# Two chunks of the next main stage are issued inside the mixing and the spectrum's transposes, and the forward w transform runs in two rounds

**Profiler page.** The page is one execution under the profiler, slowest core; times in us unless marked ns, Lnnn a source line. Parts: engine busy times, 40 slices in busy tenths (PEclk is TensorE's granted clock), DMA queues, the critical chain, the costliest instruction groups (busy, mean ns, idle before and its releaser), DMA issues. The chain is left out here.

```text
span 964.3 us, 23120 instructions; the slowest of 8 cores (956.0 to 964.3 us)
## 1 busy us (share of the span) xinstructions
PE 859.9 (89%) x9683; PEld 594.7 (62%) x9683; DVE 515.2 (53%) x1120; ACT 493.7 (51%) x763; POOL 276.5 (29%) x203
## 2 busy tenths in 40 slices
PE   5798999999999999999999999999899993997866
PEld 3485777777877767877768877767222221564644
DVE  5756566856656856646856656747100101475535
ACT  0743755554754654753754764636588881151102
POOL 1701005653603661701681701707000002300010
PEclk9999999899999999999999999999799997999899
DMA  5004006104004203103402202500000000000000
GB/s 167 1 2 99 2 3 162 36 2 99 2 3 105 95 2 77 25 2 65 135 2 51 51 2 52 196 2 1 1 1 1 6 1 20 8 1 0 1 1 6
DMA packets 30263, 35.91 MB, mean 37 GB/s; under 512 B 27280, under 2 KB 27536, under 8 KB 28240
## 3 DMA queue, kind: packets, MB, share of 16 engines
q1 hardware_dynamic: 29708, 33.97, 13.4%
q0 software_dynamic: 384, 0.39, 0.2%
q10 hardware_dynamic: 68, 0.07, 0.0%
HBM read 24.59 MB, written 9.83 MB: 36 GB/s over the span
## 5 line engine op out<-in xcount | busy, mean ns | idle before, releaser
L871 ACT ACTIVATE h<-tp,consts 128x512 f32<-128x512 f32 x160 | 138.1, 870 | 76.7 <-PE tp L462 75.5
L896 POOL TENSOR_TENSOR rstd<-var,mhalf 128x16 f32<-128x16 f32 x48 | 139.9, 2914 | 6.4
L831 DVE TENSOR_REDUCE ssum<-sq 128x16 f32<-128x512 f32 x128 | 86.5, 681 | 56.0 <-ACT sq L860 55.6
L462 PE MATMUL tp<-consts,xn 128*128 128x128 f32 x640 | 105.5, 289 | 9.0 <-DVE xn L801 3.5
L462 PEld LDWEIGHTS tp<-consts,xn 128*128 128x128 f32 x640 | 69.9, 142 | 62.6 <-issue 41.9
L449 PE MATMUL main<-convw,h 128*128 128x128 f32 x768 | 105.5, 281 | 0.0
L860 ACT ACTIVATE sq<-main 128x512 f32<-128x512 f32 x96 | 57.3, 597 | 93.2 <-PE main L433 80.7
L449 PEld LDWEIGHTS main<-convw,h 128*128 128x128 f32 x768 | 94.0, 193 | 10.6 <-issue 10.6
L720 POOL TENSOR_SCALAR t_w<-t_w 128x1152 f32<-128x1152 f32 x8 | 25.0, 3128 | 248.0 <-DVE t_w L651 248.0
L433 PE MATMUL main<-zq,consts 64*128 64x256 f32 x384 | 87.5, 429 | 3.6 <-DVE xn L822 2.8
L399 PE MATMUL aux<-consts,yd 96*32 96x128 f32 x2048 | 70.8, 280 | 11.0 <-DVE zq L651 5.0
(11 more groups left out here) (268 smaller groups left out, 1502.1 us busy)
## 6 DMA issues: line engine op xcount, KB each, us to landing
mixw<-in_tok_mix SPq DMA_DIRECT2D x4, 2304.0 KB, 14.6
y_scratch<-t_w SPq DMA_DIRECT2D x64, 144.0 KB, 3.2
yd<-y_scratch SPq DMA_DIRECT2D x8, 1152.0 KB, 7.7
mixw<-in_block_consts SPq DMA_DIRECT2D x1, 3441.5 KB, 16.5
yd<-in_x SPq DMA_DIRECT2D x2, 384.0 KB, 7.2
consts<-in_tok_consts SPq DMA_DIRECT2D x1, 488.5 KB, 5.5
xs<-in_tok_raw SPq DMA_DIRECT2D x1, 368.5 KB, 3.1
gat<-tok,rows POOLq DMA_INDIRECT x12, 2.4
```

Source lines behind the costliest of these rows:

```text
L462: mm = pe.transpose(tp[0 if turns else d % 2][:, 128 * i:128 * i + 128], xn[:, d % 2, 128 * i:128 * i + 128], ident[:, :])
L831: dve.tensor_reduce(ssum[:, c % 4, :], sq[:, c % 2, :].rearrange("p (n c) -> p n c", c=CH), AX.X, ALU.add).then_inc(red_done, 1)
L871: act.activation(out, in_, fn, bias=gb[:, 1, stage:stage + 1] if l is None else gb[:, 1, bass.ds(stage, 1)], scale=gb[:, 0, stage:stage + ...
L896: pool.tensor_tensor(rstd[:, c % 4, :], var[:, c % 4, :], mhalf[:, :], ALU.pow).then_inc(rstd_done, 2)
```

**Timings so far.**

| what | value |
| --- | --- |
| median of 3 runs | 965.55 us (965.38 to 966.02) |
| the profiled execution | 966.17 us, span of its slowest core 964.3 us |
| TensorE matmul busy | 859.9 us (89% of the span) |
| VectorE busy | 515.2 us (53%) |
| ScalarE busy | 493.7 us (51%) |
| GpSimd busy | 276.5 us (29%) |
| mean granted TensorE clock, cores | 0.967 to 0.975 |
| load of mixing weights | 4 loads of 2304 KB, 14.6 us each to landing |

**Reference program.**

```python
def spectral_conv(x, w1, w2):                      # 4 layers, M1 = M2 = 12, 32 channels, 64x64 images
    x_ft = jnp.fft.rfft2(x)
    out_ft = out_ft.at[:, :, :M1, :M2].set(jnp.einsum('bixy,ioxy->boxy', x_ft[:, :, :M1, :M2], w1))
    out_ft = out_ft.at[:, :, -M1:, :M2].set(jnp.einsum('bixy,ioxy->boxy', x_ft[:, :, -M1:, :M2], w2))
    return jnp.fft.irfft2(out_ft, s=(h, w))
...
h = layer_norm(x @ fc0_w + fc0_b, ln0_g, ln0_b)
for i in range(LAYERS):
    x1 = spectral_conv(h, w1[i], w2[i])
    x2 = einsum('bchw,oc->bohw', h, conv_w[i]) + conv_b[i]
    h = layer_norm(x1 + x2, ln_g[i], ln_b[i])
    if i < LAYERS - 1:
        h = gelu(h)
h = gelu(h @ fc1_w + fc1_b); h = gelu(h @ fc2_w + fc2_b); h = h @ fc3_w + fc3_b
```

**Patch.** The body of a main chunk becomes `pe_chunk`, and `pe_forward` gets a parameter `then` that names the main stage behind it. Chunk 0 of that stage is issued ahead of the fifth of the six mixing groups, chunk 1 ahead of the last of the three transposes of the spectrum, in the seven transforms that a convolution stage directly follows; the main stage then starts at chunk 2 (the last unit of the last stage still starts at chunk 0). In the w transform the order wave 0, wave 1, turn 0, wave 2, turn 1, wave 3, turn 2, turn 3 becomes wave 0, wave 1, turn 0, turn 1, wave 2, wave 3, turn 2, turn 3, and the turns take the banks `aux` and `tp` by turns. The waits of the sync engine ahead of the weight loads go from the first to the third chunk.

```diff
--- before.py
+++ after.py
@@ -403,6 +403,42 @@
 
         AUX_AT = {0: 2, 2: 1, 4: 0}
         EARLY_ROWS = (0, 2)
+        AHEAD = 2
+
+        def pe_half(pe, s, u, l, c, v):
+
+            m, n = base_of(s, u, l)
+            fwd = (l + 1) * UNITS + u if l is not None else LAYERS * UNITS
+            if v == 0:
+                if c in (4, 5):
+                    pe_spec_free(pe, fwd, (c - 4,))
+                if c in AUX_AT:
+                    for j in range(2):
+                        pe.wait_ge(aux_free[j], n - AUX_AT[c])
+                pe.wait_ge(main_free, after(m, c, 6))
+            else:
+
+                pe.wait_ge(half_done, m - UNITS * NCH + c + 1)
+            z0 = (c % 2 * (S // 2) + c // 2 * 4) * 2 * CH
+            rows = slice(64 * v, 64 * v + 64)
+            mm = pe.matmul(wide[c % 6].rearrange("p (q v) -> p q v", v=2)[:, :, v], inv_w[rows, :], zq[rows, z0:z0 + 8 * CH],
+                           start=(v == 0), stop=(v == 1), skip_group_check=True)
+            mm.then_inc(half_done if v == 0 else main_full, 1)
+
+        def pe_chunk(pe, s, u, l, c):
+
+            layer = l if l is not None else s - 1
+            if c == 0:
+                for j in range(2):
+                    pe.wait_ge(inv_free[j], inv_of(u, layer) + AX_C)
+                pe_half(pe, s, u, l, 0, 0)
+            for i in range(4):
+                pe.matmul(wide[c % 6][:, 128 * i:128 * i + 128], h[:, (u * S + 4 * c + i) * 128:(u * S + 4 * c + i) * 128 + 128],
+                          convw[:, layer, :] if l is None else convw[:, bass.ds(layer, 1), :], start=False, stop=False,
+                          skip_group_check=True)
+            pe_half(pe, s, u, l, c, 1)
+            if c + 1 < NCH:
+                pe_half(pe, s, u, l, c + 1, 0)
 
         def pe_main(pe, s, u, l, nxt):
 
@@ -410,48 +446,18 @@
 
 
             m, n = base_of(s, u, l)
-            layer = l if l is not None else s - 1
             turns = l is not None
             fwd = (l + 1) * UNITS + u if turns else LAYERS * UNITS
-            if s > 0:
-                for j in range(2):
-                    pe.wait_ge(inv_free[j], inv_of(u, layer) + AX_C)
-            def half(c, v):
-
-                if v == 0:
-                    if c in (4, 5):
-                        pe_spec_free(pe, fwd, (c - 4,))
-                    if c in AUX_AT:
-                        for j in range(2):
-                            pe.wait_ge(aux_free[j], n - AUX_AT[c])
-                    pe.wait_ge(main_free, after(m, c, 6))
-                else:
-
-                    pe.wait_ge(half_done, m - UNITS * NCH + c + 1)
-                z0 = (c % 2 * (S // 2) + c // 2 * 4) * 2 * CH
-                rows = slice(64 * v, 64 * v + 64)
-                mm = pe.matmul(wide[c % 6].rearrange("p (q v) -> p q v", v=2)[:, :, v], inv_w[rows, :], zq[rows, z0:z0 + 8 * CH],
-                               start=(v == 0), stop=(v == 1), skip_group_check=True)
-                mm.then_inc(half_done if v == 0 else main_full, 1)
-
-            for c in range(NCH + LAG + (1 if turns else 0)):
+            for c in range(0 if s == 0 or (s, u) == (LAYERS, 1) else AHEAD, NCH + LAG + (1 if turns else 0)):
                 if c < NCH:
-                    bank = wide[c % 6]
                     if s == 0:
+                        bank = wide[c % 6]
                         pe.wait_ge(main_free, after(m, c, 6))
                         mm = pe.matmul(bank[:, :], xt_of(u)[:, 128 * (c // 2):128 * (c // 2) + 128],
                                        embw_of(u)[:, 512 * (c % 2):512 * (c % 2) + 512], start=True, stop=True)
                         mm.then_inc(main_full, 1)
                     else:
-                        if c == 0:
-                            half(0, 0)
-                        for i in range(4):
-                            mm = pe.matmul(bank[:, 128 * i:128 * i + 128], h[:, (u * S + 4 * c + i) * 128:(u * S + 4 * c + i) * 128 + 128],
-                                           convw[:, layer, :] if l is None else convw[:, bass.ds(layer, 1), :], start=False, stop=False,
-                                           skip_group_check=True)
-                        half(c, 1)
-                        if c + 1 < NCH:
-                            half(c + 1, 0)
+                        pe_chunk(pe, s, u, l, c)
                 if LAG <= c < NCH + LAG:
                     d = c - LAG
                     pe.wait_ge(main_free, m + d + 1)
@@ -490,10 +496,13 @@
         def wave_of(k):
             return (sq[:, 0, :], sq[:, 1, :], xn[:, 0, :], xn[:, 1, :])[k % 4]
 
+        def turn_bank(t, b):
+            return (aux, tp)[t % 2][b]
+
         def wave_bank(k):
             return main[2 * ((k // 2 + 1) % 2) + k % 2]
 
-        def pe_forward(pe, s, u, l, nxt):
+        def pe_forward(pe, s, u, l, nxt, then):
 
             m, n = base_of(s, u, l)
             fwd = (0 if s == 0 else (l + 1) * UNITS) + u
@@ -522,7 +531,8 @@
             waves = fwd * AX_A
             for i in range(2):
                 pe_aux(pe, i, n)
-            for t in range(AX_A + 1):
+
+            def wave(t):
                 if t < AX_A:
                     ap, c0 = t // 2, 16 * (t % 2)
                     if t >= 2:
@@ -536,23 +546,30 @@
                                            start=True, stop=True)
                             if g == 3:
                                 mm.then_inc(wave_full[b], 1)
-                if t == AX_A:
-
-                    for j in range(2):
-                        pe.wait_ge(aux_free[j], n + AX_A // 2)
-                    for b in range(NB):
-                        pe_rows(pe, 0, b, 0)
-                if t >= 1:
-                    for b in range(NB):
-                        pe.wait_ge(wave_free[b], waves + t)
-                        pe_aux(pe, b, n + t - 1)
-                        for i in range(4):
-                            mm = pe.transpose(tp[b][:, 128 * i:128 * i + 128],
-                                              wave_of(2 * (t - 1) + b)[:, 128 * i:128 * i + 128], ident[:, :])
-                        mm.then_inc(aux_full[b], 1)
+
+            def turn(t):
+                for b in range(NB):
+                    pe.wait_ge(wave_free[b], waves + t + 1)
+                    pe_aux(pe, b, n + max(0, t - 1))
+                    if t == 0 and nxt is not None:
+                        pe.wait_ge(inv_free[b], inv_of(*nxt) + AX_C)
+                    for i in range(4):
+                        mm = pe.transpose(turn_bank(t, b)[:, 128 * i:128 * i + 128],
+                                          wave_of(2 * t + b)[:, 128 * i:128 * i + 128], ident[:, :])
+                    mm.then_inc(aux_full[b], 1)
+
+            for pair in range(AX_A // 2):
+                for t in (2 * pair, 2 * pair + 1):
+                    wave(t)
+                for t in (2 * pair, 2 * pair + 1):
+                    turn(t)
+                    if t == AX_A - 2:
+                        for j in range(2):
+                            pe.wait_ge(aux_free[j], n + AX_A // 2)
+                        for b in range(NB):
+                            pe_rows(pe, 0, b, 0)
             for b in range(NB):
-                if nxt is not None:
-                    pe.wait_ge(inv_free[b], inv_of(*nxt) + AX_C)
+                pe.wait_ge(aux_free[b], n + AX_A - 1)
                 pe_rows(pe, 2, b, 0)
             n = n + AX_A
             for y in range(KQ):
@@ -571,6 +588,8 @@
             for k in range(2 * AX_MIX):
                 j, y = k % 2, k // 2
                 bank = mix_bank(k)
+                if k == 4 and then is not None:
+                    pe_chunk(pe, *then, 0)
                 if j == 0:
                     pe.wait_ge(xs_done[y], (fwd + 1) * NB)
                 for x in range(M1 // 4):
@@ -589,6 +608,8 @@
                 mm.then_inc(aux_full[j], 1)
 
             for y in range(KQ):
+                if y == KQ - 1 and then is not None:
+                    pe_chunk(pe, *then, 1)
                 for j in range(2):
                     pe.wait_ge(aux_free[j], n + y + 1)
                 for x in range(M1 // 4):
@@ -689,7 +710,7 @@
                     ap, c0 = d // 4, 16 * (d // 2 % 2)
                     eng.wait_ge(aux_full[j], n + (d // 2 + 1))
                     copy(eng, j, tv[:, ap, j, :, :, c0:c0 + 16].rearrange("p s k (g c) -> p (s k) g c", g=4),
-                         tp[j][:, :].rearrange("p (c g n) -> p n g c", c=4, g=4)[:, 0:2 * M2]).then_inc(aux_free[j], 1)
+                         turn_bank(d // 2, j)[:, :].rearrange("p (c g n) -> p n g c", c=4, g=4)[:, 0:2 * M2]).then_inc(aux_free[j], 1)
             n = n + AX_A
             eng.wait_ge(xs_zero, 1)
             for y, b in XS_SHARE[j]:
@@ -988,13 +1009,14 @@
                         nxt = (0, 0) if u == 1 else None
                         pe_embed(pe, u)
                         pe_main(pe, 0, u, None, nxt)
-                        pe_forward(pe, 0, u, None, nxt)
```

(8 more changed lines are left out.)

**Estimate beforehand.** The prediction took TensorE to bound the transform stages and summed 965.5 + 9 (late weights) - 4.5 (pauses closed) + 1 (operand switches) - 1 (w transform) = 970 us, range 961 to 976.

**Effect.** Slower: a run takes 1.7% more time than it did.

The changed kernel took 982.55 us (median of 4 runs; 965.78 us before in the same series). The ratio is 1.0168, with a 95% interval of 1.0152 to 1.0185: it is slower by 1.7%, or 16 us.

What follows compares the result with a forecast made beforehand.

Steps and rivals of the forecast that it cites:

- TensorE bounds the transform stages, and its pauses in the mixing can be closed: Transform stages: TensorE idles little; its largest idle total, 7.1 us in six mixing pauses, can be filled by the moved chunks.
- Both chunks delay the spectrum by 2.6 to 4 us, and the weight load by as much: End of the transform: two chunks run before the last transposes, so spectrum and weight load behind it come 2.6 to 4 us later.
- About +9 us in the three stages that load weights: Three first-unit stages that load weights: the later landing makes each stage end as much later, about +9 us in all.
- Before the other stages 4.5 us are given back, less 1 us for switches: Before second-unit stages or the last: 1.0 to 1.4 us each, about 4.5 over four; extra operand switches cost perhaps 1 us.
- Two rounds of the w transform save under 1 us: The w transform: two rounds save two operand switches per transform, under 1 us in all.
- The rival, that VectorE would catch up and the time would end near 960 us: VectorE's later waits absorb the load's delay, all seven pauses close: about 960 us; faster by over 0.2% was given 0.22.

**Why the time rose by 1.7% and not by 0.5%.**

**The main cause of the outcome.** The two chunks issued ahead make the spectrum late and let the next stage's first norm begin close behind it, and each of the two costs about 1% or more.

Late spectrum: the next layer's mixing weights are loaded behind it on the same queue, and VectorE waits for them in three stages. With the load moved ahead of the spectrum's stores, and nothing else, the changed kernel fell from 1.0168 to 1.0014 of the kernel before; the same edit gave the kernel before 0.45%, so the lateness cost 1.09%, 10.5 us. In this are the lower clock of TensorE and 12 holds of VectorE, over the eight cores, by GpSimd's work on the weights, none of which is left with the load moved; they were not told apart.

Close norm: GpSimd's negation of the spectrum (3.12 us) now overlaps the first tensor_scalar of VectorE's norm, which takes 2.06 us in place of 0.17 in all seven stages that have chunks ahead; so VectorE frees the chunks' banks 1.9 us later, and TensorE waits for them. With the load moved and the negation also left out for an operation of like length on 16 elements, the kernel fell from 1.0014 to 0.9861: 1.53%, 14.8 us.

Against these stands a gain of 0.94%, 9 us, measured as 0.9861 against 0.9955 for the kernel before with its load moved. The three make 1.68% by the way they are formed (-0.94 + 1.53 + 1.09), and by the intervals of the ratios each is uncertain by about 0.3%. Six cycles from one transform to the next, by the median core of each trace, give the same picture with less scatter: 441.3 us before and 455.2 after, 439.8 and 444.0 with the load moved, 432.3 with the negation left out as well, so 9.7 us for the lateness, 11.7 for the hold and 7.5 gained.

The sizes depend on the order in which the two are taken away: with the load left late, taking the negation away brought only 982.55 to 970 or 975 us, because VectorE then waited 15.2 us for the weights on a core where it had waited 6.0. That is read from two runs.

**"TensorE bounds the transform stages, and its pauses in the mixing can be closed": right.** The pauses fell from 9.7 us in nine to 4.1 us in four. That closing them is worth time was right too, once nothing else stood in the way: 0.94%, 9 us. This is more than the 5.6 us of pauses that went, by about the uncertainty, and it holds what the two rounds of the w transform give.

**"Both chunks delay the spectrum by 2.6 to 4 us, and the weight load by as much": right in mechanism.** In the fourth transform, which starts within 0.4 us of the same time in both traces, the last copy came 4.2 us later (298.58 against 294.36) and the load 4.1 us later; counted from the start of the transform it is 3.8 and 3.7 us.

**"About +9 us in the three stages that load weights": too small.** From the start of one transform to the next, the three cycles with a load grew by 11.1 us together on the mean core (6.3 to 16.8 by core), and between the slowest cores of the two traces one of them alone by 8.7, from 75.4 to 84.2 us. The forecast left out the clock. TensorE now waits twice for VectorE there, 0.85 and 1.69 us in one stage of the slowest core, and with the end of the second wait its granted clock falls from 1.00 to 0.50, which is 1.2 GHz, for some 10 us. In windows of 25 us the mean core lost 5.0 us so, against 0.7 before, and the slowest 8.5; with the load moved ahead the mean core lost 0.9. The slowest core's span grew by 15.6 us and the mean core's by 12.8; the greater loss to the clock may be why. The Trainium skill says in "TensorE: Matmul & The Clock Gate", Part 1, that the array runs throttled unless activity releases it; the fall at the end of the two waits agrees, and so do the 0.9 us lost, in place of 5.0, where the waits for the weights are gone.

**"Before the other stages 4.5 us are given back, less 1 us for switches": this step failed.** Three cycles, from one transform to the next, that load no weights grew by 2.6 us together on the mean core (1.8 to 4.5 by core), where three quarters of the sum forecast would have been a fall of about 2.6. What the switches of operand cost was not measured by itself. The step asked only when TensorE would be ready and took for granted that VectorE would keep pace. It did not look at who is at work when the first norm starts. Before, the negation had ended 1.6 us before that norm began (298.23 and 299.84 us, behind the fourth transform). The negation moved 4.2 us later with the spectrum. The norm hardly moved (300.43 us), since its two chunks had been issued ahead: it now began 1.85 us behind the start of the spectrum's last copy, where it had begun 5.48 us behind it, and so the two met. With one chunk ahead the step met only the last 0.96 us of the negation and the kernel was at 1.0032; with two it met the last 2.06 us. It always ended when the negation did, so it is a block, not a slowing. The Trainium skill states this in "SBUF — State Buffer", section "Who interferes with whom": VectorE's tensor_scalar can run in a mode that takes the port pair shared with GpSimd, and the later of the two "fully blocks", while tensor_reduce never contends. The traces agree in both: 2.06 and 0.96 us for the tensor_scalar, and 0.7 us, as everywhere, for the two reductions beside the same negation. They do not agree for every operation of GpSimd: beside a power of 16 elements, 2.93 us long and begun 1.11 us earlier, the same tensor_scalar kept its 0.18 us.

**"Two rounds of the w transform save under 1 us": not settled.** Alone they gave 0.9985 (0.9955 to 1.0014), so they cause no loss that can be told.

**The rival, that VectorE would catch up and the time would end near 960 us: false.** In the stage looked at, VectorE has no pause of over 0.14 us in the 10 us from the landing of the weights on, so nothing is caught up, and the time rose.

**What to carry to other kernels.**

Work moved ahead of a result delays all that hangs on it. Follow the result through every queue behind it, down to loads that merely stand behind it in program order, and see whether an engine already waits at the end of that chain: here it did, by 1.67 us, and any delay had to show. Then lay out again which engines are at work beside each other. An overlap of GpSimd's and VectorE's operations on chip memory that did not exist before can cost more than the pause that was filled. When two such costs follow one another, remove both before judging either: here the order of removal decided how much each seemed to cost, and with both gone (one by leaving the negation out, the other by moving the load, which gave the kernel before 0.45% too) 1.7% slower became 1.4% faster.

**What the runs showed of the hardware.**

A GpSimd operation's length does not tell whether it blocks VectorE. The negation (tensor_scalar, 128x1152, 3.12 us) held a 0.17 us tensor_scalar until its own end in every overlap looked at: seven on a core with both chunks ahead (2.05 or 2.06 us) and seven on a core with chunk 0 alone (0.96 or 0.97 us); where the two rows were compared, their ends lay within 0.05 us. A power of 16 elements, 2.93 us long on GpSimd, left the same step at 0.18 us. It is a tensor_tensor; but another tensor_tensor of GpSimd, the 2.13 us one of 128x1152 elements in its work on the weights, did hold that step, for 1.90 us and to within 0.04 us of its own end. So the kind of operation alone does not decide it either. What it is in the power that lets VectorE go on was not tested.

The pauses of TensorE in the mixing are 0.6 to 1.7 us each, and the profile shows no cause for them. They are not random: on all eight cores, before, they stand behind the same products of the 288 that a mixing has, behind 240, 233, 210, 188, 165, 142 and 270, 247 and 225 in the eight mixings in turn (the sixth has two), mostly 22 or 23 products earlier each time. A chunk put in behind product 192 removed each of the five that stood behind it in the seven mixings that have such a chunk; the three at 188, 165 and 142 stayed, and so did that of the first mixing, which has none. One chunk did as much as two. So a chunk closes such a pause only when it stands ahead of it in the program. What ends the pauses was not isolated.
